# Gated delta: projections, output products and V products between the inverse's levels; half-width levels; keys and norms in the last chunk

**Profile.** The page is one execution under the profiler, slowest core; times in us unless marked ns, Lnnn a source line. Parts: engine busy times, 40 slices in busy tenths (PEclk is TensorE's granted clock), DMA queues, the critical chain, the costliest instruction groups (busy, mean ns, idle before and its releaser), DMA issues. The chain is left out here.

```text
span 4547.6 us, 60155 instructions
## 1 busy us (share of the span) xinstructions
PE 3674.5 (81%) x23213; PEld 3124.0 (69%) x23246; DVE 2612.6 (57%) x4877; ACT 1542.7 (34%) x2830; POOL 1006.0 (22%) x714
## 2 busy tenths in 40 slices
PE   4888888888888888867456574786899969959998
PEld 3888888888888888855222264675788856648887
DVE  3666666666666666653666744343566655536665
ACT  2444444444444444432433332122111114421111
POOL 2111111111111111122676524002211020040110
PEclk7999999999999999988777787796899979969999
DMA  2000000000000000022000033751100033310000
GB/s 75 25 22 25 25 25 25 25 25 25 25 25 25 25 25 25 2 73 81 2 0 0 14 99 85 182 134 40 42 22 8 1 99 99 85 60 1 22 8 19
DMA packets 125466, 185.04 MB, mean 41 GB/s; under 512 B 47456, under 2 KB 93952, under 8 KB 121024
## 3 DMA queue, kind: packets, MB, share of 16 engines
q1 hardware_dynamic: 122112, 172.81, 12.9%
q0 software_dynamic: 3072, 8.39, 0.6%
HBM read 132.72 MB, written 47.14 MB: 40 GB/s over the span
## 5 line engine op out<-in xcount | busy, mean ns | idle before, releaser
L3469 DVE SCALAR_TENSOR_TENSOR conv<-psum,w_conv,conv 128x511 f32<-128x511 f32 (+2 forms) x576 | 424.8, 747 | 170.9 <-ACT conv L3370 157.3
L974 ACT ACTIVATE silu<-psum 128x512 f32<-128x512 f32 x192 | 114.8, 598 | 764.1 <-PE psum L911 764.1
L3610 DVE COPY_PREDICATED inv_t<-below_t,psum 128x512 f32<-128x512 int8 x192 | 140.3, 731 | 306.2 <-PE psum L3313 305.2
L1208 PE MATMUL psum<-read,ident 128*128 128x512 f32 x256 | 179.3, 839 | 162.8 <-DVE read L1361 103.6
L1044 DVE TENSOR_TENSOR product<-silu,psum 128x512 f32<-128x512 f32 x192 | 131.8, 687 | 310.6 <-ACT silu L974 309.2
L1353 DVE TENSOR_TENSOR_SCAN state<-decay,drive 128x1024 f32<-128x1024 f32 x64 | 213.7, 3344 | 94.4 <-ACT decay L1273 87.6
L933 PE MATMUL psum<-downh,hiddenl 128*128 128x256 f32 x768 | 221.7, 289 | 25.0 <-DVE x L1034 16.4
L3370 ACT ACTIVATE conv<-psum,w_conv 128x512 f32<-128x512 f32 x192 | 130.9, 683 | 323.2 <-PE psum L3193 323.1
L1208 PEld LDWEIGHTS psum<-read,ident 128*128 128x128 f32 x256 | 60.2, 255 | 238.4 <-DVE read L1361 119.8
L1316 POOL TENSOR_TENSOR drive<-delta_x,b_row 128x1024 f32<-128x1024 f32 x64 | 199.6, 3125 | 91.9 <-ACT b_row L1257 91.6
L933 PE MATMUL psum<-downh,hiddenh 128*128 128x256 f32 x768 | 219.9, 286 | 0.0
(11 more groups left out here) (570 smaller groups left out, 10201.5 us busy)
## 6 DMA issues: line engine op xcount, KB each, us to landing
log_rows<-L_attn_a_rows SPq DMA_DIRECT2D x16, 1024.0 KB, 4.9
normed<-L_attn_a_rows SPq DMA_DIRECT2D x16, 1024.0 KB, 4.7
ks<-L_attn_a_stack_k SPq DMA_DIRECT2D x32, 448.0 KB, 7.2
raw<-L_ffn_experts SPq DMA_DIRECT2D x16, 768.0 KB, 4.4
L_attn_a_stack_k<-flat_k SPq DMA_DIRECT2D x24, 392.0 KB, 5.3
qs<-L_attn_a_stack_q SPq DMA_DIRECT2D x32, 280.0 KB, 5.8
qs<-L_attn_b_stack_q SPq DMA_DIRECT2D x32, 256.0 KB, 4.5
ks<-L_attn_b_stack_k SPq DMA_DIRECT2D x32, 256.0 KB, 4.8
```

What stands on the lines that cost most here:

```text
L1208: mm = nc.tensor.matmul(psum[:, y_bank(b, k), :], c.ident[:, :], read[:, g % 3, k * BANK:(k + 1) * BANK], start=(n == 0), stop=(n == N - 1))
L3469: ins = nc.vector.scalar_tensor_tensor(out=conv[:, h % 2, u, back:SEQ], in0=psum[:, 4 + u % 2, 0:SEQ - back], scalar=w_conv[:, u % 3, TAPS ...
L3610: nc.vector.copy_predicated(inv_t[:, g, :, :], below_t[:, n:n + 1, :].to_broadcast([P, BATCH, P]), psum[:, 2 * g + 1, :].rearrange(bank4, ...
```

**Timings so far.**

- median of 3 runs: 4551.7 us
- the profiled execution's own time: 4549.45 us
- its span: 4547.6 us
- TensorE matmul busy: 3674.5 us (81%)
- VectorE busy: 2612.6 us (57%)
- ScalarE busy: 1542.7 us (34%)
- GpSimd busy: 1006.0 us (22%)

**Reference program.**

```python
mixed = hidden_states @ W_qkv
xc = lax.conv_general_dilated(moveaxis(mixed, 1, 2), conv_w, (1,), [(K - 1, 0)], feature_group_count=CONV_DIM)
q, k, v = jnp.split(silu(moveaxis(xc, 1, 2)), [KEY_DIM, 2 * KEY_DIM], axis=-1)
q = _l2norm(q) * DK ** (-0.5);  k = _l2norm(k)
beta = sigmoid(hidden_states @ W_b)
g = -exp(A_log) * softplus(hidden_states @ W_a + dt_bias)
def step(S, inp):                       # scanned over the 512 tokens
    S = S * jnp.exp(g_t)[..., None, None]
    delta = (v_t - einsum('bhk,bhkv->bhv', k_t, S)) * b_t[..., None]
    S = S + einsum('bhk,bhv->bhkv', k_t, delta)
    return (S, einsum('bhk,bhkv->bhv', q_t, S))
o = o * silu(hidden_states @ W_z)
o = o * rsqrt(mean(o * o) + EPS) * norm_weight
return o.reshape(Bs, Ts, VAL_DIM) @ W_out
```

**Patch.** The levels' products use only the second column half of each block pair, the results of two chunks share a PSUM bank, and the last level reads 64 rows. Units 0, 1 and 2 of the next head's projections, the turning of V, and output fills 2 to 7 of the head before stand between the level products. The units in the scan move up by three, so the last chunk has none and holds key products 0 and 1, the last Silu and the last norm sums. The scan's outputs are written over V in the convolution tile. Of the diagonal blocks' corners and results ScalarE handles one quarter and GpSimd one. The three later `inner_out` copies follow the block series.

```diff
+        halves = half[:, 0:2, :, :].rearrange("p a b i -> p (a b i)")
+        halves = halves.rearrange("p (g b j) -> p g b j", g=NCHUNK, b=BATCH)
-        oz_t = lower
+        def made(h, ch):
+            return conv[:, h % 2, V::3, ch * P:(ch + 1) * P]
+        def rows_of(n):
+            return HALF if n == len(LEVELS) - 1 else P
+        def second_cols(t, n):
+            return t.rearrange("p (n h r) -> p n h r", h=2, r=2 ** LEVELS[n])[:, :, 1, :]
+        def unit_bank(h, u):
+            return 4 + u % 2 if h == 0 or u > 2 else (4, 4, 6)[u]
+        def v_bank(g):
+            return (6, 6, 4, 6)[g]
+        def fill_bank(h, i):
+            return 2 * (i % 3) if h == H - 1 else 6 - 2 * (i % 2)
...
# TensorE
+                def turn_and_half(h, n, g):
...
+                    rows = rows_of(n)
+                    for b in range(BATCH):
+                        mm = nc.tensor.transpose(psum[0:rows, 2 * g + 1, b * P:(b + 1) * P], inv_t[:, g, b, 0:rows],
+                                                 c.ident[:, :])
+                    mm.then_inc(s.turned_psum, 1)
...
+                    for b in range(BATCH):
+                        at = (g % 2) * D + b * HALF
+                        mm = nc.tensor.matmul(psum[0:rows, g // 2 * 2, at:at + HALF], lower[:, g, b, 0:rows],
+                                              second_cols(inv_t[:, g, b, :], n), start=True, stop=True)
+                    if g % 2 == 1:
+                        mm.then_inc(s.half_psum, 1)
+                def next_blocks(h, n, g):
...
+                        mm = nc.tensor.matmul(psum[0:rows, 2 * g + 1, b * HALF:(b + 1) * HALF], inv[0:rows, g, b, 0:rows],
+                                              halves[0:rows, g, b, :], start=True, stop=True)
...
+                        keys(h, 2)
+                        pe.wait_ge(s.logs_read, h + 1)
+                        out_fill(h - 1, 0)
+                        pe.wait_ge(s.mean_ready, h)
+                        keys(h, 3)
+                        out_fill(h - 1, 1)
...
+                        project(h + 1, 0)
+                    pe.wait_ge(s.z_ready, BATCH * (h + 1))
+                    turn_v(h, 0)
+                    turn_and_half(h, 0, 0)
...
+                        project(h + 1, 1)
...
+                        out_fill(h - 1, 2)
+                    next_blocks(h, 1, 0)
+                    next_blocks(h, 1, 1)
...
+                        project(h + 1, 2)
                     for ch in CH:
...
-                            project(h + 1, 3 * ch)
+                        if h + 1 < H and ch < 3:
+                            project(h + 1, 3 * ch + 3)
...
+                        if h + 1 < H and ch == 3:
+                            pe.wait_ge(s.silu_done, BATCH * (h + 2))
+                            keys(h + 1, 0)
+                            keys(h + 1, 1)
...
-                            if ch > 0:
-                                norm_sums(h + 1, ch - 1)
+                            norm_sums(h + 1, ch)
                     power(h, NCHUNK - 1)
-                        norm_sums(h + 1, BATCH - 1)
# GpSimd
+                    nc.gpsimd.tensor_copy(packed(corners, 3), quarter(lower, 3)).then_inc(s.far_corner, 1)
...
-                    for g4 in (2, 3):
-                        nc.gpsimd.tensor_copy(quarter(inv_t, g4), packed(swapped, g4)).then_inc(s.far_blocks, 1)
+                    nc.gpsimd.tensor_copy(quarter(inv_t, 3), packed(swapped, 3)).then_inc(s.far_blocks, 1)
# ScalarE
+                    nc.scalar.activation(quarter(inv_t, 2), packed(swapped, 2), ACT.Copy).then_inc(s.side_block, 1)
...
+                        if h + 1 < H and ch == 3:
+                            silu(h + 1, 3)
                         act.wait_ge(s.update_psum, n + 1)
# VectorE
+                    def put_blocks(n, g):
...
+                        nc.vector.copy_predicated(to, where.to_broadcast(list(to.shape)),
+                                                  psum[:, 2 * g + 1, 0:D].rearrange("p (b n r) -> p b n r", b=BATCH,
+                                                                                    r=2 ** LEVELS[n]))\
...
+                    if h + 1 < H:
+                        other_taps(h + 1, 0)
+                    v_out(1)
...
+                    put_blocks(0, 0)
+                    put_blocks(0, 1)
+                    v_out(2)
+                    put_blocks(0, 2)
+                    put_blocks(0, 3)
+                    v_out(3)
+                    if h + 1 < H:
+                        other_taps(h + 1, 1)
...
-                        nc.vector.tensor_tensor(oz_t[:, ch, :, :], psum[:, 2, :].rearrange(bank4, i=P),
+                        nc.vector.tensor_tensor(made(h, ch), psum[:, 2, :].rearrange(bank4, i=P),
```

More of the change, by code:

```diff
@@ L3231, in out_fill @@
                         pe.wait_ge(s.out_scaled, h + 1)
-                        pe.wait_ge(s.oz_ready, NCHUNK * (h + 1))
-                    if i >= 3:
+                    if h == H - 1 and i >= 3:
                         pe.wait_ge(s.added, FILLS * h + i - 2)
+                    if h < H - 1 and i >= 4:
+                        pe.wait_ge(s.added, FILLS * h + i - 1)
                     for e in range(2):
-                        mm = nc.tensor.matmul(psum[:, 2 * (i % 3), e * D:(e + 1) * D], oz_t[:, ch, 2 * j + e, :],
+                        mm = nc.tensor.matmul(psum[:, fill_bank(h, i), e * D:(e + 1) * D], made(h, ch)[:, 2 * j + e, :],
@@ L3237, in out_fill, with keys, turn_lower @@
                                               w_out[:, :], start=True, stop=True)
                     mm.then_inc(s.out_psum, 1)
+                def keys(h, g):
+                    for b in range(BATCH):
+                        k = chunk_of(h, b, K, g)
+                        mm = nc.tensor.matmul(psum[:, 2 * g + 1, b * P:(b + 1) * P], k, k, start=True, stop=True)
+                    mm.then_inc(s.key_products, 1)
+                def turn_lower(h, g):
+                    pe.wait_ge(s.lower_t_ready, NCHUNK * h + g + 1)
+                    for b in range(BATCH):
+                        mm = nc.tensor.transpose(psum[:, 2 * g, b * P:(b + 1) * P], lower_t[:, g, b, :], c.ident[:, :])
+                    mm.then_inc(s.lower_psum, 1)
@@ new lines, in queries, with turn_v @@
+                def queries(h, g):
+                    for b in range(BATCH):
+                        mm = nc.tensor.matmul(psum[:, 2 * g + 1, b * P:(b + 1) * P], chunk_of(h, b, K, g),
+                                              chunk_of(h, b, Q, g), start=True, stop=True)
+                    mm.then_inc(s.query_products, 1)
+                def turn_v(h, g):
+                    for b in range(BATCH):
+                        mm = nc.tensor.transpose(psum[:, v_bank(g), b * P:(b + 1) * P], chunk_of(h, b, V, g),
+                                                 c.ident[:, :])
+                    mm.then_inc(s.v_turned, 1)
@@ new lines, in turn_and_half @@
+                def turn_and_half(h, n, g):
+                    if n == 0:
+                        pe.wait_ge(s.blocks_ready, 2 * (h + 1))
+                        pe.wait_ge(s.side_block, h + 1)
+                        pe.wait_ge(s.far_blocks, h + 1)
+                        pe.wait_ge(s.inner_ready, NCHUNK * h + g + 1)
+                    else:
+                        pe.wait_ge(s.next_ready, L * h + (n - 1) * NCHUNK + g + 1)
+                    rows = rows_of(n)
+                    for b in range(BATCH):
+                        mm = nc.tensor.transpose(psum[0:rows, 2 * g + 1, b * P:(b + 1) * P], inv_t[:, g, b, 0:rows],
+                                                 c.ident[:, :])
+                    mm.then_inc(s.turned_psum, 1)
+                    if n == 0 and g % 2 == 0:
+                        pe.wait_ge(s.z_ready, BATCH * h + g // 2 + 1)
+                    for b in range(BATCH):
+                        at = (g % 2) * D + b * HALF
[3 more added lines that the diff above has]
+                        mm.then_inc(s.half_psum, 1)
@@ new lines, in next_blocks @@
+                def next_blocks(h, n, g):
+                    pe.wait_ge(s.half_ready, 2 * (len(LEVELS) * h + n) + g // 2 + 1)
+                    pe.wait_ge(s.turned_ready, L * h + n * NCHUNK + g + 1)
+                    rows = rows_of(n)
+                    for b in range(BATCH):
+                        mm = nc.tensor.matmul(psum[0:rows, 2 * g + 1, b * HALF:(b + 1) * HALF], inv[0:rows, g, b, 0:rows],
+                                              halves[0:rows, g, b, :], start=True, stop=True)
+                    mm.then_inc(s.next_psum, 1)
@@ L3246, in _ @@
                 for h in HEADS:
[L3247 to L3254, removed]
@@ L3255, in _ @@
-                    if h > 0:
[L3256 to L3270, removed]
+                    if h == 0:
+                        pe.wait_ge(s.silu_done, BATCH)
+                        for g in CH:
+                            keys(0, g)
```

(168 more changed lines are left out.)

92 lines of the change are left out of this document (42 added, 50 removed).

**Estimate beforehand.** TensorE was taken to bound the gated-delta stage: 95 + 8.5 - 1 = 102.5 us a head, 9.5 less. Over 15 head boundaries, 4552 - 143 = 4409, put down as 4405 us, range 4345 to 4475 us.

**After the run.** Faster: a run takes 3.3% less time than it did.

The changed kernel took 4398.96 us (median of 4 runs, 4389.51 to 4418.77) against 4547.3 us for the kernel before (4 runs, 4542.19 to 4553.47): a ratio of 0.9673, 95% interval 0.9639 to 0.9707.

A forecast was written before the change was run, and what follows sets the result against it.

The forecast's parts named there:

- filled idle time and less slow clock: Gated-delta heads: moved work fills TensorE's 12.7 us idle and leaves less slow clock, 9.5 us less a head.
- the gain at the head's start: Head's start: last norm sums and half the key products move into the last chunk, ending a 3.41 us wait.
- halved columns give TensorE nothing: Levels: weights set the pace, 0.115 us a pass with one column against 0.117 with 128, so no gain.
- the last level may give 1 to 2 us: Last level: its weights halve as well as its columns, which may save TensorE 1 to 2 us.
- The strongest way to the other side: Scan and levels: in-order queues let Silu or convolution taps delay steps, over 10 us a head, some 4570 us; slower 0.04.
- a stretch of 112 us for a head: Steady head before the change: 112 us long, with TensorE busy for 99.3 us and idle for 12.7 us.
- 95 us of work at full clock: One head: some 95 us of full-clock TensorE work, plus about 17 us of idling and slow clock.
- the output products among the slow work: Head's start before the change: output products run slowly, along with norm sums and key products, after the 3.41 us wait.
- 1 us off for saved work: One head's sum: 1 us subtracted in 95 + 8.5 - 1, as the change removes little TensorE work.
- 7 us idle: Changed head: idle time left is about 3 us at the block chain, 2 at head's start, 2 in last chunk.
- 1 to 2 us of slow clock: Changed head: 1 to 2 us lost to slow clock remain in the sum.
- six output products fill the levels: Levels: six output products placed there, where TensorE never waited on anything long; no separate size given.

**Why the prediction was right in its time and where a step of it missed.**

**The main cause.** Moving TensorE's work is what made the kernel faster, not making it smaller. The levels are the three rounds of products that put the inverse together from its blocks. With all the moved work in place and the levels at their old full width the kernel took 4406.3 us, ratio 0.9688 (0.9672 to 0.9704), where the whole change has 0.9673 (0.9639 to 0.9707). In that variant TensorE does the same passes a head as before, yet a head falls from 116.07 to 105.58 us: idle time from 12.71 to 6.59 us, and busy time from 103.36 to 98.99 us, which, for the same passes, is time no longer run at half clock. The prediction forecast 4405 us from filled idle time and less slow clock, and that is the mechanism found. The variant also keeps what the change moved on the other engines (a quarter of the blocks' corner and result copies each on ScalarE and GpSimd, products of VectorE put behind the block series); no run takes these away, so their share is not shown.

**Without the moved projections, norm sums and keys the gain is gone.** The prediction put the gain at the head's start, with the last norm sums and half the keys taken into the last chunk. With the projections put back into the scan, and the norm sums and keys back with them, the kernel took 4621.49 us, 1.017 of the kernel before (1.0143 to 1.0198), TensorE's wait for the last squares returned (2.98 us), and the norm sums behind it took 3.57 us instead of 1.84. A head took 16.9 us more than in the changed kernel; of these 5.4 are idle and 11.4 busy time at a lower clock (0.85 against 0.95). The levels stayed narrow and ran at half clock for 22 us of a head, so a part of the loss comes from the two together.

**The step that missed: the narrow levels were taken for harmless.** The prediction said that halved columns give TensorE nothing, that the last level may give 1 to 2 us, and left it there. By passes that was nearly so: at full clock the three narrow levels take 24.7 us (where useless products kept TensorE busy ahead of them), the wide ones 29.5 us less about 1.8 of half clock, so 3.0 us a head, a wait shorter by 0.3 among them, where the sum had 1. But narrowing alone made the kernel slower, 4759.2 us, 1.0478 (1.0452 to 1.0503), since TensorE, after its wait of 5.0 us for the diagonal blocks, ran the narrow passes at 1.2 GHz for 38 us a head, where the wide passes were back at 2.4 GHz within 4.5 us. Filling that wait with 18 products that nobody reads took 277 us off (4482.67 us): the wait ahead of the levels, together with the narrow passes behind it, kept the clock down, and in these kernels neither did so alone. In the change a projection and a turning of V stand ahead of the levels, the wait is 3.85 us, and the half clock ends after about 6 us in thirteen heads, but after some 20 us in two (one of them takes 112.31 us instead of 105.82). What decides between 6, 20 and 38 us is open. Against the variant with full-width levels the narrow ones save about 2.3 us of work and 0.6 us of idle time a head and pay 3.2 us for half clock, which lasts 6 instead of 3 us in the first level and another 3.4 us at the head's start, where no wait is and where the full-width variant stays at full clock. So narrowing comes out at nothing in the whole change.
The Trainium skill (TensorE: Matmul & The Clock Gate, "What's actually happening") says that a gate lets half or all of the clock's pulses through, by how busy TensorE has been recently. The granted clock of the kernel before fell to 0.50 inside its two longest waits, which agrees; the 38 us of narrow passes at half clock went on while TensorE was busy for 42.23 of 42.80 us.

**The strongest way to the other side.** The prediction named queue order: a Silu ahead of the last update, or taps ahead of a level's copy. It did not come: inside the scan TensorE waits 0.5 us a head for VectorE's products (0.8 before) and 0.3 us for convolution taps, and not at all for a level's copy. The real way to a slower kernel was the clock, through the narrow passes, and it was not named; the variant with the projections back in the scan, slower than the kernel before, shows that it was near.

**Sizes in the sum.** The prediction took a stretch of 112 us for a head; a head is 116.07 us. Its 95 us of work at full clock were some 97.6 (103.36 less about 5.8 of stretching: 1.7 in the norm sums, 2.2 in the keys, 1.8 in the first level, which it left out). It counted the output products among the slow work; they ran at a granted clock of 1.00, 32 of them in 7.10 us. Of its three terms it took 1 us off for saved work, and 2.5 were saved; it left 7 us idle, and 5.98 were measured; it left 1 to 2 us of slow clock, and 4.8 were measured (1.7 at the head's start, 3.1 in the first level). So less half clock, which was to give some 3 us of the gain, gave 1.0. It forecast 9.5 us less a head, and 10.25 were measured: 6.7 of idle time, 2.5 of work and 1.0 of half clock. That the misses offset each other is luck, and so is the last step: 15 times 10.25 would be 154 us, the two long intervals took some of it back (139.6 us in the profiled executions), and the medians differ by 148 us, where 143 were forecast. Its 4409 us were then put down as 4405, which is no rounding; it changes nothing here.

**The fills.** The prediction let six output products fill the levels. In one execution with all eight at the head's start a head took 105.81 us, as in the changed kernel, though the wait for VectorE's adds (1.82 us) was back; three other executions of that kernel took 4486 to 4500 us at a lower mean clock. Their place gained nothing in the first, and whether it steadies the clock is open: the four executions of the changed kernel stayed between 4389.51 and 4418.77 us. What the last level's narrow weights are worth by themselves is open too: without them the kernel took 4469.42 us, 70 more than the changed one, but most of that came from every third head, 9.7 us longer at a clock of 0.88.

**What to carry to other kernels.**

Where TensorE sets the pace, ask first what it waits for and what it runs right after each wait, at which clock; moving independent work into the waits can pay twice. A smaller matmul is not always cheaper: here levels of half the width, and nothing else changed, cost 4.8% of the kernel's time, and filling the wait ahead of them turned that into 1.5% less than before. Try such a shrinking alone and together with the moves, as the two do not add.

**What the runs showed of the hardware.**

- Useless work made a kernel faster: with narrow levels and nothing moved, 18 products of 512 columns (4.1 us a head) in the wait ahead of them took it from 4759.2 to 4482.67 us.
- In the kernel that was only narrowed, TensorE ran the levels' passes at half clock for 38 us a head, busy for 42.23 of 42.80 us; with 128 columns in the same places it was at full clock within 4.5 us. In the changed kernel narrow passes were back at full clock after 6 us in most heads.
- At full clock eight passes take 1.06 us with 128 columns and weights of 128 columns, 1.00 us with 64 columns, and 0.68 us once the weights have 64 columns too. The Trainium skill (TensorE: Matmul & The Clock Gate, "LDWEIGHTS (loading the stationary operand)") says that a weight load takes time by its columns and not by its contraction rows; the shorter time with weights of 64 columns agrees, and no run here changes the contraction rows alone.
- One program on one core can take 4398 or 4500 us: the variant with all output products at the head's start did, at a mean granted clock of 0.885 and 0.866.
- VectorE's corner copies took longer once GpSimd made one of them at the same time. These are the copies of VectorE before, and then of VectorE and GpSimd in the changed kernel:

```profile
953.92 1.24 DVE L3562 COPY square<-lower 32x512 f32<-32x512 f32 x2
```

```profile
990.14 2.02 DVE L3687 COPY square<-lower 32x512 f32<-32x512 f32 x2
...
990.27 1.42 POOL L3186 COPY square<-lower 32x512 f32<-32x512 f32 x1 [11.38 <-DVE lower L3656]
```

Two copies took 2.02 us instead of 1.24 with GpSimd's running beside them; a ScalarE copy ran beside them in both kernels. The Trainium skill (SBUF — State Buffer, "Who interferes with whom") says that VectorE, in the modes that use two ports and that a copy can enter, shares a pair of ports with GpSimd, and that one instruction holds the pair to its end. The longer time agrees, though no run took GpSimd's copy away alone.
